# Moving expert routing into the sublayers ahead of it, and a step order of linear attention, in a decoder of four layers

## The chip, the cores and the metric

The kernel runs on one core of a Trainium2 chip. The metric is the device time of one execution in microseconds. PE is TensorE, DVE VectorE, ACT ScalarE, POOL GpSimd and SP the queue from which most transfers are issued.

## What is computed

A decoder of four layers with three sublayers each, on 16 sequences of 128 tokens with 256 features. Behind each sublayer stands `x = layernorm(x + f(x))`. Three of the twelve sublayers send tokens to experts, and one is linear attention; these matter here.

```python
# L0 attn: linear attention, 16 heads, 64 features (causal sums over earlier tokens)
q_prime = relu(einsum('bhld,hdm->bhlm', q, proj)); k_prime = relu(...)
out = (context / (norm[..., None] + 1e-06)) @ out_w + out_b
# L0 ffn: softmax attention over 16 sequences at a time, then 8 experts, the best 2
x1 = x + attn; hn2 = layernorm(x1, ln2_w, ln2_b)
rp = softmax(hn2 @ router_w.T); topw, topi = top_k(rp, 2)
y = einsum('tef,efh->th', gelu(einsum('th,ehf->tef', hn2, w1)) * gates[:, :, None], w2)
# L1 ffn: one expert of 8 per token, by the floor of a key
expert_idx = mod(floor(einsum('btd,d->bt', x, wr) + br), 8)
# L2 ffn: a shared expert on all tokens, and the best 2 of 8 by a sigmoid
shared_out = silu(xf @ sw1) * (xf @ sw3) @ sw2
s = sigmoid(xf @ router_w.T); _, topk_idx = top_k(s + router_bias, 2)
```

## The kernel before

Tokens lie on the 128 partitions, one sequence in each of 16 blocks of x. Four sequences are a group (`GROUPS` 4, `NB` 4), two are a half or pair. Each sublayer is one block of instruction streams, one per engine, written out by hand; `end_sublayer` is a barrier of all engines. Engines work through their streams in order and wait for each other by semaphores.

`l0_attn` runs 16 steps, one per sequence. In step k PE makes the scores of sequence k (`score`), the context of k - 1, every step one quarter of q and k for a coming half (`piece("qk", ...)`, list `made_in`), the turn of the context (`turn`), then the features of that same quarter (`features`), and beside them values, outputs or turns (`beside`). ACT copies q and k (`project_take`) and takes the features through Relu (`features_take`). DVE masks scores (`mask`), divides (`divide`), takes values or outputs (`values_take`, `output_take`, with the norm's statistics and every fourth sequence its root), and last a piece of the RWKV scan that is made ahead for layer 1 (`wkv.pieces_dve`). PE's features wait for the masks of step k, since both use the same PSUM banks.

`l0_ffn_attention` runs the second attention through `Heads16`: 16 steps and five more that drain it. Per step DVE takes maxima of scores (L453), adds them to q (L463), divides, and then does what `rest` gives: norms of coming and finished groups. POOL adds the residual base of a group (L1198) and normalises it (L275).

`l0_ffn_experts`, `l1_ffn` and `l2_ffn` use the class `Sparse`. Its parts: logits on PE (64 passes of 128x8); top-2 or floor on DVE; `count_pe` counts with two matmuls how many earlier tokens chose an expert; `slots_dve` makes from it each token's slot and, behind this, weights and a table of tiles; `run_pool` writes each sequence's rows to its slots in DRAM by indirect DMAs (L1343), one per sequence and choice; `run_sp` waits for table and scatters and then loads tile after tile of 256 slots with its expert's weights (L1322, L1324); `run_pe` turns a tile (L1372) and makes hidden (L160) and output (L169). There are 23, 15 and 23 tiles. Before `run_sp` SP issues the weights of the next sublayer (`prefetch`, L3448).

In `l1_attn`, ahead of `l1_ffn`, DVE works per group through maxima, context (L1976), residual and a second norm behind a gate (`second`, L1997); ACT normalises (L1890).

## Time and profile before

| | us |
|---|---|
| median of 3 runs | 3032.79 (3028.5 to 3034.46) |
| profiled execution | 3029.43, its span 3027.3 |
| `l0_attn`, by the windows | 30.7 to 226.5 |
| attention of the L0 ffn | 418.0 to 668.8 |
| its experts | 668.8 to 975.0 |
| `l1_attn` | 975.0 to 1161.8 |
| `l1_ffn` | 1161.8 to 1469.0 |
| `l2_ffn` | 1826.7 to 2092.0 |

| engine | busy us | share |
|---|---|---|
| PE | 2333.8 | 77% |
| DVE | 1541.4 | 51% |
| ACT | 932.7 | 31% |
| POOL | 803.1 | 27% |

Times in the rows count from the start of the span. The shares are means over sublayers with different limits, so the stage windows and the timelines at a stage's edges are read, not the shares. In a timeline row the two first numbers are start and length, and the bracket is how long the engine stood before, and for whom. PE passes of f32 count more than one per matmul.

### The profile page before, as it was taken

How to read it: one execution, taken by the hardware profiler on the slowest of the kernel's cores; microseconds unless marked ns; L12 is line 12 of the kernel's file. 1: busy time of each engine (PE TensorE's matmuls, PEld its weight loads, DVE VectorE, ACT ScalarE, POOL GpSimd, SP SyncE). 2: the span in 40 equal slices, each digit the busy share in tenths (PEclk: the TensorE clock that was granted, in tenths of full speed). 3: DMA queues.
4: the chain of work that ended last, by engine and by line, in shares of the span. 5: the costliest groups of instructions: out<-in, count | busy, mean ns of one | idle time of the engine just before them, and what ended most of it. 6: DMA issues, size and time to landing. Idle time of an engine off the chain costs nothing. (4 is left out here: it accounts for less than half of the span.)

```text
span 3027.3 us, 37468 instructions
## 1 busy us (share of the span) xinstructions
PE 2333.8 (77%) x14321; PEld 1552.7 (51%) x14366; DVE 1541.4 (51%) x2929; ACT 932.7 (31%) x1391; POOL 803.1 (27%) x596
## 2 busy tenths in 40 slices
PE   6878749871991881998467877995798896767998
PEld 5655536551881770887234664682344342344554
DVE  3664854442224544010664454234398989935454
ACT  3323313220110341221123331112666564423341
POOL 1121311214004002000201011203588889711221
PEclk9989969985995975999678997997899999978999
DMA  4116010003653002553100001372110101010000
GB/s 140 64 36 220 22 46 1 1 12 125 208 193 122 22 8 80 196 199 127 46 0 22 2 2 75 121 233 59 57 38 19 56 11 46 0 46 1 8 8 15
DMA packets 103792, 203.22 MB, mean 67 GB/s; under 512 B 8832, under 2 KB 79744, under 8 KB 97728
## 3 DMA queue, kind: packets, MB, share of 16 engines
q1 hardware_dynamic: 95936, 179.85, 17.7%
q0 software_dynamic: 7680, 20.98, 2.2%
q8 instruction: 116, 1.90, 0.3%
q14 instruction: 60, 0.49, 0.1%
HBM read 142.99 MB, written 57.80 MB: 66 GB/s over the span
## 5 line engine op out<-in xcount | busy, mean ns | idle before, releaser
L3068 POOL TENSOR_TENSOR l_attn_ring<-l_attn_ring,l_attn_c_rows 128x1024 f32<-128x1024 f32 x128 | 301.4, 2355 | 98.4 <-DVE l_attn_ring L2988 97.8
L2988 DVE TENSOR_TENSOR_SCAN l_attn_ring<-bank,l_attn_ring 128x512 f32<-128x512 f32 x256 | 299.1, 1210 | 20.3 <-ACT bank L2885 16.2
L2748 PE MATMUL bank<-l_attn_ring,identity 128*128 128x512 f32 x512 | 257.5, 626 | 54.7 <-POOL l_attn_ring L3068 41.6
L160 PE MATMUL bank<-x_features,weights 128*128 128x512 f32 x544 | 252.1, 610 | 9.2 <-DVE x_features L1151 4.4
L2885 ACT ACTIVATE bank<-l_attn_step,l_attn_minus_exp_a_log 128x508 f32<-128x508 f32 x256 | 174.0, 685 | 194.0 <-DVE l_attn_ring L2988 192.7
L2982 DVE TENSOR_TENSOR l_attn_ring<-l_attn_step_times_input,bank 128x1024 f32<-128x1024 f32 x128 | 153.6, 1200 | 79.7 <-POOL l_attn_step_times_input L3038 63.9
L2748 PEld LDWEIGHTS bank<-l_attn_ring,identity 128*128 128x128 f32 x512 | 97.1, 197 | 164.9 <-issue 100.8
L160 PEld LDWEIGHTS bank<-x_features,weights 128*128 128x128 f32 x544 | 105.0, 196 | 137.7 <-issue 131.0
L3251 PE MATMUL bank<-l_ffn_hidden_parts,l_ffn_sign_weights 128*128 128x512 bf16 x752 | 165.1, 379 | 0.8
L453 DVE TENSOR_REDUCE negmax_slots<-bank 128x16 f32<-128x2048 f32 x48 | 109.8, 2287 | 100.2 <-PE bank L345 99.8
L160 PE MATMUL bank<-l_ffn_tile_xT,l_ffn_tile_weights 128*128 128x256 f32 x664 | 151.2, 383 | 0.5 <-DVE l_ffn_tile_xT L1485 0.4
L169 PE MATMUL bank<-l_ffn_tile_weights,l_ffn_hidden 128*128 128x256 f32 x664 | 149.3, 379 | 0.0
L1350 POOL DMA_INDIRECT l_ffn_tile_weights<-expert_slots,l_ffn_slot_number x48 | 46.9, 978 | 372.6 <-DMA expert_slots<-l_ffn_tile_y 358.6
L169 PE MATMUL bank<-weights,x_features 128*128 128x256 f32 (+2 forms) x448 | 131.1, 448 | 12.3 <-PEq L122 10.6
L160 PEld LDWEIGHTS bank<-l_ffn_tile_xT,l_ffn_tile_weights 128*128 128x128 f32 x664 | 127.3, 192 | 18.6 <-DVE l_ffn_tile_xT L1485 0.7
L169 PEld LDWEIGHTS bank<-l_ffn_tile_weights,l_ffn_hidden 128*128 128x128 f32 x664 | 123.5, 190 | 15.4
L1343 POOL DMA_INDIRECT expert_slots<-x_tokens,l_ffn_slot_number x48 | 46.4, 967 | 291.2 <-DVE l_ffn_slot_number L1441 205.1
L3251 PEld LDWEIGHTS bank<-l_ffn_hidden_parts,l_ffn_sign_weights 128*128 128x128 bf16 x768 | 75.2, 98 | 89.9
L169 PEld LDWEIGHTS bank<-weights,x_features 128*128 128x128 f32 x448 | 94.1, 247 | 46.1 <-issue 36.5
L1416 ACT ACTIVATE l_ffn_hidden<-bank,l_ffn_tile_weights 128x256 f32<-128x256 f32 x120 | 50.4, 471 | 204.1 <-PE bank L160 204.1
L1485 DVE COPY l_ffn_tile_xT<-bank 128x512 f32<-128x512 f32 x38 | 26.2, 691 | 158.4 <-PE bank L1372 158.4
L151 PE MATMUL bank<-identity,x_tokens 128*128 128x128 f32 x160 | 34.1, 377 | 88.1 <-DVE x_tokens L199 88.1
(566 smaller groups left out, 4382.8 us busy)
## 6 DMA issues: line engine op xcount, KB each, us to landing
l_ffn_tile_weights<-l_ffn_experts SPq DMA_DIRECT2D x15, 2180.0 KB, 8.7
ffn_experts_tile_weights<-l_ffn_experts_experts SPq DMA_DIRECT2D x23, 1024.0 KB, 5.4
expert_slots<-zeros SPq DMA_DIRECT2D x8, 2048.0 KB, 13.4
l_attn_c_rows<-state_outputs SPq DMA_DIRECT2D x64, 256.0 KB, 3.2
l_ffn_tile_weights<-l_ffn_experts SPq DMA_DIRECT2D x23, 512.0 KB, 4.4
l_ffn_tile_x<-expert_slots SPq DMA_DIRECT2D x38, 256.0 KB, 2.8
expert_slots<-l_ffn_tile_y SPq DMA_DIRECT2D x38, 256.0 KB, 4.8
expert_slots<-zeros SPq DMA_DIRECT2D x1, 5888.0 KB, 28.3
```

The lines of the kernel that those rows point to most:

```text
L160: mm = pe.matmul(out, w[:, f, m * P:(m + 1) * P], src[:, f, :], start=start and f == 0, stop=stop and f == k - 1)
L169: mm = pe.matmul(out, srcT[:, f, seq(b)], w[:, f, :], start=start and f == 0, stop=stop and f == k - 1)
L453: nc.vector.reduce_max(net.negmax[k % 2][:, :, SHIFT_ROW].rearrange("p (t r) -> p r t", t=4), self.scores.rearrange("p r (t k) -> p r t k" ...
L1343: nc.gpsimd.indirect_dma_start(net.slots_dram, bass.IndirectOffsetOnAxis(ap=self.slot_no[k][:, b:b + 1], axis=0), source[:, b, :], None).t ...
L1350: nc.gpsimd.indirect_dma_start(self.rows[k][:, b, :], None, net.slots_dram, bass.IndirectOffsetOnAxis(ap=self.slot_no[k][:, b:b + 1], axis ...
L1416: ins = net.nc.scalar.activation(self.hidden[t % 2][:, m, :], bank[:, (m % 2) * TILE:(m % 2 + 1) * TILE], self.func, bias=self.b1(t, m))
L2748: mm = pe.matmul(net.banks[SUMS[j]][:], net.ident[:], ring[n % 4][:, j, :], start=s == 0, stop=s == STATES - 1)
L2885: nc.scalar.activation(by_seq(net.banks[DECAY[j]][:])[:, :, 1:], by_seq(dt[:, m, :])[:, :, 1:], ACT.Exp, scale=a[:, m * STATES + s:m * STA ...
L2982: tt(ring[n % 4][:], dtu[:, 2 * half_:2 * half_ + 2, :], net.banks[B_ROW[n % 2]][:].unsqueeze(1).broadcast_to([P, 2, T]), ALU.mult).then_i ...
L2988: nc.vector.tensor_tensor_scan(ring[n % 4][:, j, :], net.banks[DECAY[j]][:], ring[n % 4][:, j, :], 0.0, ALU.mult, ALU.add).then_inc(state_ ...
L3068: tt(ring[n % 4][:], ring[n % 4][:], c_row[:, n % STATES, :].unsqueeze(1).broadcast_to([P, 2, T]), ALU.mult).then_inc(out_ready, 1)
L3251: mm = pe.matmul(bank(m)[:], w1[:, k, m * P:(m + 1) * P], part[:, k, :], start=k == 0 and i == 0, stop=k == 7 and i == 2)
```

## The change

Five edits in one.

1. `l0_attn`: q and k of a quarter are made and copied one step ahead of its features (the first one ahead of the loop), and DVE's scan piece goes ahead of the takes.
2. A class `Routing` takes counts, slots, weights, table and scatters out of `Sparse`. The routing of the L0 ffn moves from the experts' sublayer into the attention's steps, by groups, in steps given by a table; the attention has 24 steps instead of 21. Logits are made with the router's 8 columns as weights and 512 tokens moving, so they come out as 8 rows of 512, which DVE copies to SBUF and PE turns back. POOL scatters group 0 ahead of the base of group 2, group 1 behind the base of group 3, groups 2 and 3 at the end.
3. `run_sp` loads the weights of tile 0 ahead of its wait for the scatters; the next sublayer's weights go behind the early tiles. ACT loads its Gelu table at the start.
4. The routing of `l1_ffn` moves into the tail of `l1_attn`, in rounds of 4, 4 and 8 sequences.
5. `l2_ffn`: logits as in 2, copied by ACT; PE turns them back behind the second of four gate-and-up pairs. Marks for the top-2 are in bf16; 16 chained additions replace the scan over sequences.

```diff
+ROUTE = {"logits": (9, 13, 17, 20), "shift": (10, 14, 18, 21), "choose": (11, 15, 20, 22), "mark": (12, 16, 20, 22), "place": (13, 17, 21, 23),
+         "weigh": (15, 19, 23, 23)}
+def logits_pe(pe, out, xT, router):
+    for f in range(FT):
+        mm = pe.matmul(out[0:EXPERTS, :], router[:, f, :], xT[:, f, :], start=f == 0, stop=f == FT - 1)
+    return mm
+def turn_logits_pe(pe, net, out, rows):
+    for b in range(NB):
+        mm = pe.transpose(out[:, b * EXPERTS:(b + 1) * EXPERTS], rows[0:EXPERTS, seq(b)],
+                          net.ident[0:EXPERTS, 0:EXPERTS])
+    return mm
...
 # l0_attn, PE
+                piece("qk", 1, 0)
...
-                    for m in made_in(k):
+                    for m in made_in(k + 1):
                         piece("qk", *m)
...
 # l0_attn, ACT
+                    for m in made_in(k + 1):
+                        project_take(*m)
                     for m in made_in(k):
-                        project_take(*m)
                         features_take(*m)
...
 # l0_attn, DVE
+                    wkv.pieces_dve(dve, chain, k)
                     for kind, i in beside(k):
...
-                    wkv.pieces_dve(dve, chain, k)
...
 # l0_ffn_attention, DVE, behind the norms of rest(k)
+                    for kind, do in (("place", place), ("shift", shift), ("choose", choose), ("mark", mark),
+                                     ("weigh", lambda of: route.weights_dve(chain, of_group(of)))):
+                        for of in routed_in(k, kind):
+                            do(of)
...
 # l0_ffn_attention, POOL
+                route.scatter_pool(pool, normed, of_group(0))
                 base(GROUPS - 2)
...
                 base(GROUPS - 1)
+                route.scatter_pool(pool, normed, of_group(1))
+                pool.wait_ge(x_ready, SEQUENCES)
+                for g in range(2, GROUPS):
+                    route.scatter_pool(pool, normed, of_group(g))
...
+    def sofar_dve(self, chain, of):
+        for n in range(of.start, of.stop):
+            chain(nc.vector.tensor_tensor(self.sofar[:, n + 1, :], self.sofar[:, n, :], self.mask[:, n, :], ALU.add))
...
 # Sparse.run_sp
+        early = min(self.rooms, self.x_rooms)
+        load_w(0)
+        sp.wait_ge(self.scattered, 16 * SEQUENCES * (self.rows_moved + self.top_k))
+        load_x(0)
+        for t in range(1, early):
+            load_x(t)
+            load_w(t)
+        prefetch(sp)
...
 # l1_attn, DVE
+                    if g == GROUPS - 1:
+                        dve.wait_ge(net.ready["l1_ffn"], 16)
+                        keys_of(0)
+                        choose(0)
                     divide(g)
                 second(GROUPS - 2)
+                place(0)
                 residual(GROUPS - 1)
                 turns.roots(chain, GROUPS)
+                keys_of(1)
+                choose(1)
                 second(GROUPS - 1)
                 turns.roots(chain, GROUPS + 1)
+                place(1)
+                keys_of(2)
+                keys_of(3)
+                choose(2)
+                place(2)
+                route.table_dve(chain)
...
 # l2_ffn, PE
                 for g in range(GROUPS):
-                    for b in range(NB):
-                        mm = project_tokens(pe, logits[:, g * NB + b, :], net.xT_all[:, g, :, :], b, router)
-                mm.then_inc(logits_in_psum, 1)
+                    logits_pe(pe, net.banks[ROWS_IN[g]], net.xT_all[:, g, :, :], router).then_inc(rows_in_psum, 1)
...
+                        if g == 0 and m == 1:
+                            turn_logits()
```

DVE in `l0_attn`, a step in which values are taken (`values_and_one`) and the scan piece is the quotient of the scans, between two masks (`l_attn_scores`). Before, and then after:

```order
L903 TENSOR_SCALAR l_attn_denominator<-bank 128x16
L904 RECIPROCAL l_attn_denominator<-l_attn_denominator 128x16
L905 TENSOR_TENSOR l_attn_context<-bank,l_attn_denominator 128x256
L873 TENSOR_TENSOR values_and_one<-bank,weights 128x32x16
L620 RECIPROCAL scans<-scans 128x4x128
L621 TENSOR_TENSOR quotient<-scans 128x512
L895 TENSOR_TENSOR l_attn_scores<-bank,causal_keep_kq 128x1024 x2
```

```order
L944 TENSOR_SCALAR l_attn_denominator<-bank 128x16
L945 RECIPROCAL l_attn_denominator<-l_attn_denominator 128x16
L946 TENSOR_TENSOR l_attn_context<-bank,l_attn_denominator 128x256
L658 RECIPROCAL scans<-scans 128x4x128
L659 TENSOR_TENSOR quotient<-scans 128x512
L914 TENSOR_TENSOR values_and_one<-bank,weights 128x32x16
L936 TENSOR_TENSOR l_attn_scores<-bank,causal_keep_kq 128x1024 x2
```

The two scan instructions moved ahead of the take that waits for PE.

POOL from the third group's work in `l0_ffn_attention` to the start of the experts' tiles; `normed` are the rows that are scattered to `expert_slots`. Before, and then after:

```order
L275 TENSOR_SCALAR normed<-normed,l_ffn_attention_x_mean_var,l_ffn_attention_x_rstd 128x256 x4
L1198 TENSOR_TENSOR x_tokens<-x_tokens,normed 128x1024
L275 TENSOR_SCALAR normed<-normed,l_ffn_attention_x_mean_var,l_ffn_attention_x_rstd 128x256 x4
L1198 TENSOR_TENSOR x_tokens<-x_tokens,normed 128x1024
L1077 UNCONDITIONAL_BRANCH
L122 ISA
L1597 UNCONDITIONAL_BRANCH
L1343 DMA expert_slots<-normed,l_ffn_experts_slot_number 22272x256 x32
```

```order
L275 TENSOR_SCALAR normed<-normed,l_ffn_attention_x_mean_var,l_ffn_attention_x_rstd 128x256 x4
L1483 DMA expert_slots<-normed,fn_experts_route_slot_number 22272x256 x8
L1301 TENSOR_TENSOR x_tokens<-x_tokens,normed 128x1024
L275 TENSOR_SCALAR normed<-normed,l_ffn_attention_x_mean_var,l_ffn_attention_x_rstd 128x256 x4
L1301 TENSOR_TENSOR x_tokens<-x_tokens,normed 128x1024
L1483 DMA expert_slots<-normed,fn_experts_route_slot_number 22272x256 x24
L1127 UNCONDITIONAL_BRANCH
```

Eight scatters stand ahead of the third group's base now, 24 behind the last, and all of them ahead of the sublayer's end.

SP at the start of `l0_ffn_experts`. Before, and then after:

```order
L3448 DMA weights<-l_attn 128x1540
L1319 TENSOR_LOAD l_ffn_experts_tile_table
L1319 ISA x2
L1321 TENSOR_LOAD l_ffn_experts_tile_table
L1321 ISA x2
L1322 ISA
L1322 DMA l_ffn_experts_tile_x<-expert_slots 128x2x256
L1324 REGISTER_ALU
L1324 DMA l_ffn_experts_tile_weights<-l_ffn_experts_experts 128x2048
```

```order
L1553 TENSOR_LOAD ffn_experts_route_tile_table
L1553 ISA x2
L1554 REGISTER_ALU
L1554 DMA l_ffn_experts_tile_weights<-l_ffn_experts_experts 128x2048
L1543 TENSOR_LOAD ffn_experts_route_tile_table
L1543 ISA x2
L1545 ISA
L1545 DMA l_ffn_experts_tile_x<-expert_slots 128x2x256
```

The next sublayer's weights are gone from the front, and a tile's weights stand ahead of its rows.

## Rows read from the trace of the kernel before

**Rows 1.** Windows, l0_attn: us, busy (instructions) PE PEld DVE ACT POOL, PEclk, DMA, GB/s

```profile
30.70:226.50 195.80, 154.79 (x1664) 125.05 (x1664) 124.20 (x222) 64.28 (x87) 32.80 (x34) 0.91 0.17 56
```

**Rows 2.** Timeline, l0_attn, a plain step: start, us, engine, line, op, out<-in, [idle before]

```profile
59.64 2.06 PE L773 MATMUL bank<-l_attn_features 64*128 64x128 f32 x32 [0.16 <-ACT l_attn_features L838]
...
62.63 1.99 PE L735 MATMUL bank<-x_features,weights 128*128 128x256 f32 x8
...
64.67 0.84 ACT L832 ACTIVATE l_attn_qk<-bank,weights 128x256 f32<-128x256 f32 x2 [1.31 <-PE bank L735]
...
65.61 1.15 PE L762 MATMUL bank<-l_attn_qk,weights 32*128 32x256 f32 x16 [0.54 <-issue]
...
68.83 2.55 PE L773 MATMUL bank<-l_attn_features 64*128 64x128 f32 x32 [2.08 <-ACT l_attn_features L838]
```

**Rows 3.** Timeline, l0_attn, steps that DVE's masks hold

```profile
79.53 0.69 DVE L873 TENSOR_TENSOR values_and_one<-bank,weights 128x512 f32<-128x512 f32 x1 [2.76 <-PE bank L169]
...
86.66 1.15 PE L762 MATMUL bank<-l_attn_qk,weights 32*128 32x256 f32 x16 [1.44 <-DVE l_attn_scores L895]
...
118.56 2.09 PE L762 MATMUL bank<-l_attn_qk,weights 32*128 32x256 f32 x16 [4.15 <-DVE l_attn_scores L895]
120.57 3.78 PE L169 MATMUL bank<-weights,x_features 128*128 128x256 f32 x8
```

**Rows 4.** Timeline, end of the L0 ffn's attention and start of its experts

```profile
638.06 4.84 POOL L275 TENSOR_SCALAR normed<-normed,ffn_attention_x_mean_var,l_ffn_attention_x_rstd 128x256 f32<-128x256 f32 x4 [2.44 <-DVEq L271]
...
648.83 1.88 PE L1088 MATMUL bank<-identity,normed 128*128 128x128 f32 x8
...
668.82 13.79 PE L169 MATMUL bank<-weights,x_features 128*128 128x8 f32 x64 [1.79 <-PEq L122]
...
696.78 1.22 POOL L1343 DMA_INDIRECT expert_slots<-normed,_ffn_experts_slot_number  x1 [35.61 <-DVE _ffn_experts_slot_number L1449]
...
704.57 0.18 DVE L1476 CAST l_ffn_experts_tile_table<-_ffn_experts_tile_expert 128x23 int32<-128x23 f32 x1
...
704.64 0.96 POOL L1343 DMA_INDIRECT expert_slots<-normed,_ffn_experts_slot_number  x1 [0.30 <-issue]
...
736.24 0.96 POOL L1343 DMA_INDIRECT expert_slots<-normed,_ffn_experts_slot_number  x1 [0.30 <-issue]
...
740.31 0.42 SPq L1322 DMA_DIRECT2D l_ffn_experts_tile_x<-expert_slots  x1
...
747.39 8.11 PE L160 MATMUL bank<-l_ffn_experts_tile_xT,ffn_experts_tile_weights 128*128 128x256 f32 x32
```

**Rows 5.** Timeline, end of l1_attn and start of l1_ffn

```profile
1151.77 1.29 DVE L1997 TENSOR_TENSOR l_attn_gate<-l_attn_gate,bank 128x512 f32<-128x512 f32 x2 [3.28 <-ACT l_attn_gate L1898]
...
1158.84 2.07 ACT L1890 ACTIVATE x_tokens<-x_tokens,l_attn_turn_shift,l_attn_turn_rstd 128x256 f32<-128x256 f32 x4 [5.13 <-DVEq L1648]
...
1161.84 1.23 DVE L2073 TENSOR_TENSOR residual_sum<-x_tokens,weights 128x1024 f32<-128x1024 f32 x1 [3.09 <-PEq L122]
...
1178.40 0.17 DVE L1441 CAST l_ffn_slot_number<-l_ffn_slot 128x16 int32<-128x16 f32 x1
...
1202.43 0.41 SPq L1322 DMA_DIRECT2D l_ffn_tile_x<-expert_slots  x1
...
1213.38 3.19 PE L160 MATMUL bank<-l_ffn_tile_xT,l_ffn_tile_weights 128*128 128x256 f32 x7
```

**Rows 6.** Timeline, PE in l2_ffn, and at the start of l3_attn (last row)

```profile
1826.72 13.79 PE L169 MATMUL bank<-weights,x_features 128*128 128x8 f32 x64 [1.67 <-PEq L122]
1840.36 16.36 PE L160 MATMUL bank<-x_features,weights 128*128 128x512 f32 x32
...
1877.15 13.90 PE L160 MATMUL bank<-x_features,weights 128*128 128x512 f32 x32
...
2092.82 9.55 PE L160 MATMUL bank<-x_features,weights 128*128 128x512 f32 x16 [1.67 <-PEq L122]
```

**Rows 7.** Groups by line, DVE, 418.0 to 668.8: count | busy, mean ns | idle before

```profile
L453 DVE TENSOR_REDUCE negmax_slots<-bank 128x16 f32<-128x2048 f32 x16 | 36.7, 2292 | 39.6 <-PE bank L345 39.4
```

## What the change will do

> **What bounds the kernel now.** I read the windows by stage first. The kernel is a row of sublayers with a barrier behind each, so a microsecond counts only if it lies on the chain inside one stage. In `l0_attn` PE is busy 154.79 of 195.80 us at a granted clock of 0.91, the other engines far less [rows 1]. The timelines then tell which wait ends last.
>
> In `l0_attn` a step is a ring: PE scores, makes q and k of the next half (1.99 us), ACT copies them (0.84 for the two copies), PE forms features (1.15), ACT takes these, and only then PE scores again. PE stands 0.54 us before the features because ACT's copy ends last, and 2.08 before the scores; score to score is 68.83 - 59.64 = 9.19 us [rows 2]. In other steps DVE's masks come last: DVE stands 2.76 us for PE's value matmuls, with scan work queued behind that wait, and PE then stands 1.44 us. Where DVE also makes a norm's root (two steps) PE stands 4.15 us, and behind this eight matmuls of 128x256 take 3.78 us against 1.99 and the features 2.09 against 1.15, about twice: the lower of the two clocks [rows 2, 3].
>
> In front of two expert stages PE does nothing for tens of us. In `l0_ffn_experts` the logits take 13.79 us, to 682.6; 14.2 us of DVE's routing later POOL starts its 32 scatters, at 696.78, and the last starts at 736.24. SP's first load goes at 740.31, PE's first hidden matmul at 747.39 [rows 4]. In `l1_ffn` the keys start at 1161.84, the slots are there at 1178.57, 16 scatters follow, and the first hidden matmul comes at 1213.38 [rows 5]. In `l2_ffn` routing lies beside the shared expert, and only its head, 13.79 us of logits, is open [rows 6].
>
> **The change, part by part.**
>
> *l0_attn.* q and k one step ahead take ACT's copy out of the ring: 0.54 us in each of some 14 steps, 7.5 us [rows 2]. Scan work ahead of the takes fills the 2.76 us that DVE stood for PE, so masks come earlier. I count five held steps with waits like 1.44; of what is left after the 0.54 I take 0.6 each, 3 us. In a root step the 4.15 us shrink by up to 2.76, some 2.5; and if the shorter wait no longer drops the clock, 1.8 + 0.9 come back too [rows 3]. I count half of that: 3.8 each, 7.5 for both steps. Sum **-18 us**. Bounds: -7 (the 0.54 alone) and -24 (all the clock back and all waits). It could cost something only if the takes, now behind the scans, came too late for PE; they have the 2.76 us to spare.
>
> *l0 routing, the gain.* The expert stage now begins with its tables made. Behind the attention stay the last group's logits, and the choice for groups 2 and 3. The logits of four groups are in size the row of 9.55 us (16 passes with 512 columns, cold), so 2.4 us a group [rows 6]; copy, turn and copy back add some 1.5. DVE's routing of 16 sequences took 14.2 us to the first scatter; now two groups, each a quarter as wide, stand behind each other, in instructions of which the shortest cost 0.18 [rows 4]: I take 13 (bounds 10 and 16). From 668.8, where the old stage began, the last eight scatters start at 668.8 + 3.9 + 13 = 685.7 and at (736.24 - 696.78) / 31 = 1.27 us each end by 697; those of groups 1 and 2 are behind POOL by then. The table, ready at 704.75, 8 us behind the first scatter before, now lies under the 10 us of scatters. With a barrier (0.9, from 1160.91 to 1161.84) and the old 7.1 us from first load to hidden (same bytes, weights first) hidden starts at 706, 41 us earlier [rows 4, 5].
>
> *l0 routing, the price.* The work moves into attention's steps: DVE's old routing and picks of 16 us become some 8 a group, an estimate from their count of 40 instructions at quarter width; 25 us for three groups. DVE stands 39.6 us before its 16 maxima, so a step has 2.5 us of room there, and most pieces (0.5 to 2.4 us) fit [rows 7]. PE's logits partly lie in its own waits. POOL's first eight scatters, 10.2 us, now stand ahead of the third group's base and normalise; that normalise ended at 642.9, PE needs its rows at 648.83: 6 us are free, so up to 4 may show [rows 4]. I take +5 (bounds 0 and +13). Sum **-36 us** (bounds -41 and -26).
>
> At the scatters a rule speaks against the change. POOL's first seven scatters, beside DVE's picks and table (to 704.75), are (704.64 - 696.78) / 6 = 1.31 us apart, the 25 behind them, with DVE idle, (736.24 - 704.64) / 25 = 1.26 [rows 4]. The Trainium skill, "SBUF — State Buffer", section "Who interferes with whom", says that DVE instructions with two SBUF inputs or in a two-port mode can block POOL. The trace shows next to none of it for these scatters; if it held for the last eight, under which the 6 us of table now lie, the time would be 6 us more by an estimate from the same rows, 2961 instead of 2955.
>
> *SP's order.* Weights of tile 0 go ahead of the wait for the scatters, the next stage's weights behind the early tiles. Both are used later than the tiles beside them; I cost it at nothing, hidden by the first tiles' 8 us of matmuls each. If that cover were gone, one tile's load would show, some 5 us.
>
> *l1 routing.* The old chain from keys to slots took 16.7 us, 9.9 of it eight passes over keys of 1.23 [rows 5]. Now half of the keys and of the choice is made inside attention. Behind the last normalise (1160.91) stay about one group's keys (2.5), the small instructions (6.8), and some 3 by which choosing the second round overruns DVE's wait of 3.28 and holds the last group: slots at 1173.3. Eight scatters instead of 16 end at 1184.6; barrier; first load 1186.2 against 1202.43, and the old 10.95 us to hidden give 1197.1 against 1213.38, -16. I take **-15.5** (bounds -17, and -10 if the other pieces do not fit into DVE's waits) [rows 5].
>
> *l2.* Logits of 13.79 become 9.55; the first gate-and-up group, 16.36 us with part at the low clock, comes nearer to a later group's 13.90; 16 small turns cost some 1.5: -4.2 - 2.5 + 1.5 = -5.2 us. The top-2 with bf16 marks is shorter, 16 chained additions are longer than the scan they replace; together between -2.5 and +3, I take nothing. **-5.5** (bounds -8 and -2) [rows 6]. Two more table loads of ACT lie under PE's 14 us.
>
> **Sum.** -18 - 36 - 15.5 - 5.5 = -75 from the profiled 3029.43: 2954.4. That run lies 3.4 under the median of 3032.79, so 2954 to 2958. I say **2955**.
>
> **Rivals.** (a) *Routing lengthens the attention.* Its step is a ring through DVE; where a norm's statistics already fill the room, pieces go on the ring. If half of the 25 us does, and POOL's scatters hold group 2, the stage loses 12 more: 2967. For it: the shift of two groups lies in steps that carry statistics too. Against it: 39.6 us of DVE standing in one place of the steps [rows 7]. (b) *The ring in `l0_attn` stays*: DVE's masks come last in every step, and q and k a step early only wait. The gain is 0 to 7: 2966 to 2973. For it: the 1.44 and 4.15 us are DVE's; against: the 0.54 is ACT's [rows 2, 3]. (c) *Everything fits*, all lower bounds: 2939. (d) *Slower, by the clock in `l0_attn`.* Behind a wait of 4 us PE's matmuls took twice as long [rows 3]. The change alters the small waits of each step. If it left PE at 1.2 GHz through the stage, its 154.79 us at 0.91, 141 at the full clock, become 282, and the stage 282 + 41 of waits, 127 more than before: 2955 + 18 + 127 = 3100. It decides from a mean clock of about 0.66, where the stage takes 57 us more than before and all other gains are gone. Against it: the change takes waits away, and waits of 0.54 and 1.44 left the clock up [rows 1 to 3]. (e) *It doesn't do what it says*: slots of group 1 come late, and POOL, which works in order, has 24 scatters instead of 16 behind the attention: +10, 2965.
>
> **Numbers.** Forecast, 2944 to 2962: 0.53. (a) 0.18, (b) 0.12, (c) 0.09, (e) 0.05, (d) 0.03. No more than 0.2 may be left out: the range goes from (c), 2938, to (a) and (b) together, 2980. A measurement of this kernel tells about 0.2%, 6 us, from no change; only (d) and a rest of many small losses reach that: faster 0.96, same 0.01, slower 0.03.
>
> **What would show it.** In the trace after: score to score in plain steps of `l0_attn` 8.6 to 8.8 us, PE's waits for masks in root steps under 2 us, the stage near 178 us. In the attention of the ffn DVE's waits before its maxima shrink while the 16 steps take at most 5 us more; the last scatter starts some 27 us behind the last x features, and hidden follows the first load by 7 us. In `l1_ffn` hidden starts 36 us behind `l1_attn`'s last normalise, not 52. In `l2_ffn` the first product ends 5 us earlier. I am wrong if the attention's steps stretch by more than 1 us each, if PE's clock in `l0_attn` falls under 0.9, or if the first tiles wait for weights.

## The result, and the profile after

The changed kernel takes 2960.11 us, the median of eight runs (2957.12 to 2962.79); the kernel before took 3027.61 beside it. The ratio is 0.9774, with a 95% interval of 0.9763 to 0.9784, so 67.5 us less. The forecast was 2955, range 2938 to 2980. The total is 5 us off, and part of that closeness is luck: inside, the term for the L0 routing was 7 too large, smaller misses of both signs cancel, and 4.1 us came in stages that the forecast had put at nothing. The profiled execution took 2961.22 us with a span of 2959.4; all times below are of its trace and of those of the experiments.

The same place in both traces, subtracted, gives each step's share (us, positions from the span's start):

| Place | before | after | so far | step | forecast |
|---|---|---|---|---|---|
| SP's issue at the start of `l0_xattn` | 226.50 | 209.51 | -17.0 | `l0_attn` -17.0 | -18 |
| SP's issue at the start of the L0 ffn's attention | 428.58 | 411.56 | -17.0 | 0 | 0 |
| last x features of that attention, end on DVE | 667.88 | 658.25 | -9.6 | price of the routing +7.4 | +5 |
| first hidden of the L0 experts | 747.39 | 701.53 | -45.9 | gain of the routing -36.2 | -41 |
| SP's issue at the start of `l1_attn` | 977.31 | 932.13 | -45.2 | tiles +0.7 | 0 |
| first hidden of `l1_ffn` | 1213.38 | 1155.36 | -58.0 | -12.8 | -15.5 |
| first matmul of `l2_ffn` | 1826.72 | 1769.29 | -57.4 | +0.6 | 0 |
| first tile of `l2_ffn`, PE's turn | 1943.39 | 1879.60 | -63.8 | -6.4 | -5.5 |
| end of the span | 3027.3 | 2959.4 | -67.9 | -4.1 | 0 |

**`l0_attn`.** The windows view of the changed kernel answers to [rows 1]. Its columns are the same:

```profile
30.90:209.50 178.60, 151.58 (x1664) 123.01 (x1664) 129.20 (x222) 64.27 (x87) 32.41 (x34) 0.92 0.19 62
```

The stage is 17 us shorter while PE's busy time fell by 3 only: waits went. The stage's length less PE's busy time, the time in which PE stood, is 27 us against 41. The timeline of PE shows a step that answers to [rows 2]:

```profile
118.83 2.06 PE L811 MATMUL bank<-l_attn_features 64*128 64x128 f32 x32
...
124.18 1.15 PE L800 MATMUL bank<-l_attn_qk,weights 32*128 32x256 f32 x16
...
127.58 2.06 PE L811 MATMUL bank<-l_attn_features 64*128 64x128 f32 x32
```

PE goes from features to scores with nothing in brackets, score to score in 8.75 us against 9.19. The root steps kept a wait. All engines' timeline at the first of them, against [rows 3]:

```profile
108.01 1.19 POOL L608 TENSOR_TENSOR exp_k_v<-exp_k,ctx_features 128x512 f32<-128x512 f32 x1 [30.87 <-ACT exp_k L596]
108.14 1.08 DVE L247 TENSOR_TENSOR l_attn_x_room<-l_attn_x_rstd 128x4 f32<-128x4 f32 x1
...
109.16 0.72 POOL L974 TENSOR_TENSOR x_tokens<-x_tokens,weights 128x256 f32<-128x256 f32 x1
...
109.26 0.65 DVE L248 SCALAR_TENSOR_TENSOR l_attn_x_room<-l_attn_x_room,l_attn_x_var 128x4 f32<-128x4 f32 x1
...
112.63 2.09 PE L800 MATMUL bank<-l_attn_qk,weights 32*128 32x256 f32 x16 [3.51 <-DVE l_attn_scores L936]
...
114.65 3.78 PE L169 MATMUL bank<-weights,x_features 128*128 128x256 f32 x8
...
153.87 1.15 PE L800 MATMUL bank<-l_attn_qk,weights 32*128 32x256 f32 x16 [3.32 <-DVE l_attn_scores L936]
```

Two instructions of DVE's root on 128x4 numbers take 1.08 and 0.65 us, where their neighbours of the same lines take 0.16. Both end within 0.03 us of the POOL operation that was running: 109.22 against 109.20, and 109.91 against 109.88. PE then waits 3.51 us, and the matmuls behind the wait run at the lower clock again (3.78 us). After the wait of 3.32 us at the next root step the features took 1.15 us, so there the clock stayed. The forecast counted two root steps; a third stands where the steps drain, and there PE waits 4.62 us (5.90 before). The change made the collision itself: in the kernel before, and in e2 below, where the scan stands behind the takes, nine instructions of L247's form in this stage took 0.16 us on average, as POOL's product, which waits for ACT's `exp_k` and with it for DVE's scan, came behind the root.

**The attention of the L0 ffn.** DVE's waits before its maxima, 39.6 us in [rows 7], fell by 4.7. The group view:

```profile
L454 DVE TENSOR_REDUCE negmax_slots<-bank 128x16 f32<-128x2048 f32 x16 | 36.6, 2291 | 34.9 <-PE bank L346 34.8
```

The same collision stands at the place where POOL's first scatters were put, by the timeline of POOL and DVE:

```profile
621.38 0.96 POOL L1483 DMA_INDIRECT expert_slots<-normed,xperts_route_slot_number  x1 [0.30 <-issue]
...
622.37 2.37 POOL L1301 TENSOR_TENSOR x_tokens<-x_tokens,normed 128x1024 f32<-128x1024 f32 x1
622.53 2.24 DVE L269 TENSOR_SCALAR l_ffn_attention_x_var<-ffn_attention_x_mean_var 128x4 f32<-128x4 f32 x1
```

POOL's base stands behind eight scatters without a gap, and DVE's instruction on 128x4 numbers lasts 2.24 us, to 0.03 us behind the end of the base.

**Behind the attention**, against [rows 4], the timeline of all engines:

```profile
658.40 3.20 PE L519 MATMUL bank<-x_features,weights 128*8 128x512 f32 x4 [1.07 <-DVE x_features L1222]
...
661.63 0.68 DVE L1216 COPY ctx_tokens<-bank 8x512 f32<-8x512 f32 x1 [3.38 <-PE bank L519]
...
668.13 0.17 DVE L1438 CAST xperts_route_slot_number<-l_ffn_experts_route_slot 128x4 int32<-128x4 f32 x1
...
669.08 0.96 POOL L1483 DMA_INDIRECT expert_slots<-normed,xperts_route_slot_number  x1 [7.61 <-DVE xperts_route_slot_number L1438]
...
688.06 0.96 POOL L1483 DMA_INDIRECT expert_slots<-normed,xperts_route_slot_number  x1 [0.30 <-issue]
...
692.69 1.28 ACT L227 ACT_TABLE_LOAD   x1 [23.80 <-PEq L122]
...
693.67 0.37 SPq L1554 DMA_DIRECT2D ffn_experts_tile_weights<-l_ffn_experts_experts  x1
...
701.53 2.08 PE L160 MATMUL bank<-l_ffn_experts_tile_xT,ffn_experts_tile_weights 128*128 128x256 f32 x4 [0.24 <-DVE l_ffn_experts_tile_xT L1658]
```

The slots of group 2 are there at 668.30, sixteen scatters run from 669.08 to 689.02 without a gap, and the next sublayer begins 3.67 us behind the last. Before the choice of group 2 DVE stands 3.38 us for PE's logits of group 3, which it has to copy.

**l1**, against [rows 5], the timeline of all engines:

```profile
1117.80 2.08 ACT L2045 ACTIVATE x_tokens<-x_tokens,l_attn_turn_shift,l_attn_turn_rstd 128x256 f32<-128x256 f32 x4 [7.96 <-DVEq L1787]
...
1129.32 0.17 DVE L1431 CAST l_ffn_route_slot_number<-l_ffn_route_slot 128x8 int32<-128x8 f32 x1
...
1139.12 0.96 POOL L1483 DMA_INDIRECT expert_slots<-x_tokens,l_ffn_route_slot_number  x1 [0.30 <-issue]
...
1143.99 0.34 SPq L1554 DMA_DIRECT2D l_attn_tile_weights<-l_ffn_experts  x1
1145.13 1.54 SPq L1545 DMA_DIRECT2D l_attn_tile_x<-expert_slots  x2
...
1155.36 1.22 PE L160 MATMUL bank<-l_attn_tile_xT,l_attn_tile_weights 128*128 128x256 f32 x2
```

From the last normalise (1119.88) to hidden are 35.5 us against 52.5. From the stage's start to that normalise are 187.75 against 183.60: the keys and choices inside the attention made it 4.2 longer. The first load goes 3.91 us behind the last scatter.

**l2**, against [rows 6], PE's timeline:

```profile
1769.29 9.27 PE L519 MATMUL bank<-x_features,weights 128*8 128x512 f32 x16 [1.93 <-PEq L122]
1778.48 7.13 PE L160 MATMUL bank<-x_features,weights 128*128 128x512 f32 x16
1785.55 1.16 PE L526 MATMUL bank<-identity,ctx_tokens 8*128 8x8 f32 x16
1786.64 7.13 PE L160 MATMUL bank<-x_features,weights 128*128 128x512 f32 x16
```

The logits take 9.27 us for 13.79, the first gate-and-up group 14.26 for 16.36, the turns 1.16. The last row of the table, -4.1, is 2.5 in the tiles of `l2_ffn` (90.26 us for 92.79; PE stood three times for a tile's rows, 1.5 us, and not once after) and 1.6 in the stages behind it. The forecast had put both at nothing; that the new order of SP's loads brings the 2.5 is likely, and no run tests it.

### The profile page after: what moved, and what is told of

Read it like the earlier page. It is cut to its first block and busy times, and to the rows that moved or that the text cites. A ratio compares the mean times of both kernels' runs of the same rounds, so it can differ in the third digit from the quotient of the medians.

```text
span 2959.4 us, 37547 instructions
## 1 busy us (share of the span) xinstructions
PE 2321.7 (78%) x14270; PEld 1532.0 (52%) x14315; DVE 1569.1 (53%) x3087; ACT 936.6 (32%) x1400; POOL 802.5 (27%) x596
## 5 line engine op out<-in xcount | busy, mean ns | idle before, releaser
L1639 ACT ACTIVATE l_attn_hidden<-bank,l_attn_tile_weights 128x256 f32<-128x256 f32 x120 | 50.3, 470 | 187.4 <-PE bank L160 187.4
L160 PE MATMUL bank<-l_attn_tile_xT,l_attn_tile_weights 128*128 128x256 f32 x480 | 108.0, 384 | 0.0
L169 PE MATMUL bank<-weights,x_features 128*128 128x256 f32 (+1 forms) x320 | 99.6, 469 | 8.4 <-PEq L122 6.7
L169 PE MATMUL bank<-l_attn_tile_weights,l_attn_hidden 128*128 128x256 f32 x480 | 105.9, 379 | 0.0
L160 PEld LDWEIGHTS bank<-l_attn_tile_xT,l_attn_tile_weights 128*128 128x128 f32 x480 | 92.5, 193 | 13.2 <-DVE l_attn_tile_xT L1654 0.3
L169 PEld LDWEIGHTS bank<-l_attn_tile_weights,l_attn_hidden 128*128 128x128 f32 x480 | 90.2, 190 | 11.7
L436 ACT ACTIVATE l_xattn_probs<-bank 128x2048 f32<-128x2048 f32 x32 | 60.1, 1877 | 103.9 <-PE bank L346 103.9
L3530 DVE TENSOR_TENSOR l_ffn_hidden_rest<-l_ffn_hidden_fp,l_ffn_hidden_part 128x512 f32<-128x512 f32 x32 | 30.0, 937 | 107.7 <-ACT l_ffn_hidden_fp L3501 85.5
L169 PEld LDWEIGHTS bank<-weights,x_features 128*128 128x128 f32 x320 | 65.0, 208 | 39.4 <-issue 30.0
L160 PE MATMUL bank<-l_ffn_experts_tile_xT,ffn_experts_tile_weights 128*128 128x256 f32 x368 | 85.0, 385 | 0.2 <-DVE l_ffn_experts_tile_xT L1658 0.2
```

The source lines that it names most:

```text
L160: mm = pe.matmul(out, w[:, f, m * P:(m + 1) * P], src[:, f, :], start=start and f == 0, stop=stop and f == k - 1)
L169: mm = pe.matmul(out, srcT[:, f, seq(b)], w[:, f, :], start=start and f == 0, stop=stop and f == k - 1)
L436: nc.scalar.activation(self.probs[k % 2][:].rearrange("p r t q -> p r (t q)"), self.shifted, ACT.Exp, scale=self.scale).then_inc(self.exp_ ...
L1639: ins = net.nc.scalar.activation(self.hidden[t % 2][:, m, :], bank[:, (m % 2) * TILE:(m % 2 + 1) * TILE], self.func, bias=self.b1(t, m))
```

## The experiments

All edits are against the changed kernel, shown from it to the experiment; each ratio is to the kernel before, measured beside it. One thing bounds how the single traces can be read: `l0_attn`, from SP's issue at its start to the next sublayer's, took 175.4 to 180.6 us in the eight traces in which its code was the changed kernel's. The spread is PE's clock: the stage's length less PE's busy time is 26.9 us in all eight, and the busy time goes from 148.4 to 153.7. The wait at the second root step is the same in all, 3.32 to 3.35 us. Behind it features and the eight matmuls took 1.15 and 2.0 us in three traces, at a granted clock of 1.00, about twice that in three others, e3 among them, at 0.50 to 0.51, and changed from one to the other in two, 0.63 to 0.65. The timeline of e3:

```profile
151.33 2.09 PE L800 MATMUL bank<-l_attn_qk,weights 32*128 32x256 f32 x16 [3.32 <-DVE l_attn_scores L936]
```

### l0_attn undone, and half undone

q and k back in their own step, and the scan behind the takes (e1), or the scan alone (e2):

```diff
 # e1: PE, and ACT alike; e2 leaves this as it is
-                    for m in made_in(k + 1):
+                    for m in made_in(k):
                         piece("qk", *m)
...
 # e1 and e2: DVE
-                    wkv.pieces_dve(dve, chain, k)
                     for kind, i in beside(k):
...
+                    wkv.pieces_dve(dve, chain, k)
```

> The changed kernel with the edit of l0_attn taken back (q and k again in the step of their features, scan piece again behind the takes), all else as changed. If the stage table of the two traces tells the edit's worth (the stage went from 195.8 to 178.6 us, and nothing later depends on it), this is 17 us slower than the changed kernel's 2960: 2977, 0.983 of before. Rival: part of the 17 us is the clock and would be given back or gained elsewhere; then 2968 to 2972.

> Only the scan piece goes back behind the takes; q and k stay one step early. By the prediction's split (7.5 us for q and k, 10.5 for the scans) the stage loses 9 to 10 us: 2969 to 2970, plain steps stay at 8.7 us, held steps wait for masks again (about 1.0 us, root steps over 4). Rival (b) of the prediction, masks come last everywhere and q and k a step early only wait: 2975 to 2977. Second rival, the ACT copy was all of it: 2960 to 2963.

e1 took 2977.46 us, ratio 0.9833 (0.9820 to 0.9846): the edit is worth 17.4 us. e2 took 2974.18, ratio 0.9825 (0.9811 to 0.9838): q and k a step early alone bring 3.3 us (medians of five runs each, 2973.7 to 2976.2 against 2975.1 to 2978.3), the scan's place, on top of them, 14.1. The waits of PE from 95 to 235 us say why. Columns: engine and line, what is waited for, us in total, times, longest. Of the changed kernel, then of e2:

```profile
PE bank L800 <- DVE l_attn_scores L936: 6.8, 2, 3.5
...
PE bank L824 <- DVE l_attn_scores L936: 4.6, 1, 4.6
```

```profile
PE bank L800 <- DVE l_attn_scores L936: 14.1, 6, 4.4
PE bank L824 <- DVE l_attn_scores L936: 5.9, 1, 5.9
```

With the scan behind the takes PE stands in six of these steps for DVE's masks, 14.1 us, as much as with the edit undone altogether (13.9 in e1). ACT's copy is no longer late there, and little is won by it: the masks come last instead. The forecast had put its 0.54 us into some 14 steps. The waits of the kernel before show it in six (the whole stage, 30 to 235 us):

```profile
PE bank L762 <- issue: 3.7, 6, 1.0
```

The windows view of e2's stage, from its first matmul to the next sublayer's, shows the same split without the clock. Its columns are those of [rows 1]:

```profile
31.18:223.73 192.55, 154.59 (x1664) 124.05 (x1665) 124.05 (x222) 64.27 (x88) 33.70 (x34) 0.90 0.17 57
```

PE stood 41.0 us before the change and in e1, 38.0 in e2 and 26.9 in the changed kernel: 3.1 us of waits go with q and k, 11.0 more with the scan, and the rest is PE's busy time. No run moves the scan alone, so what it would bring without q and k is open.

### l1's routing back in the next sublayer, with the weights ahead of the scatters or behind

e3 takes keys, choice, slots and scatters out of `l1_attn` and computes them at the start of `l1_ffn`, for all sixteen sequences at once. e10 is e3 with the first weights of `l1_ffn` behind the wait for the scatters, as before the change:

```diff
 # e3 and e10: l1_attn, DVE and POOL
-                        keys_of(0)
-                        choose(0)
...
-                for of in ROUNDS:
-                    pool.wait_ge(x2_ready, of.stop)
-                    route.scatter_pool(pool, net.x_all, of)
...
 # e3 and e10: l1_ffn, POOL
+                route.scatter_pool(pool, net.x_all, every)
                 experts.run_pool(pool)
...
 # e10: run_sp, in l1_ffn alone
-        load_w(0)
         sp.wait_ge(self.scattered, 16 * SEQUENCES * (self.rows_moved + self.top_k))
         load_x(0)
+        load_w(0)
```

> The routing of l1_ffn goes back into its own sublayer in one round (keys, choice, slots, 16 scatters behind the barrier; weights of tile 0 still ahead of the scatter wait, no scatter in l1_attn). If the move is worth what the traces show between the first hidden matmuls of l0 and l1, 12.8 us, this is 2973. But now the barrier of l1_attn has no scatters ahead of it and the 2180 KB of weights land under the scatters; if a barrier behind POOL's scatters costs some 3 us more than another, the loss is smaller: 2968 to 2970.

> l1's routing back in the next sublayer (as in the run e3_l1_routing_back), and there the first weights again behind the wait for the scatters. Theory: e3 was worth only 5.5 us against the changed kernel because with the routing back the weights ahead of the wait do save 5 to 6 us (they land under the 20 us of scatters); without that, the first hidden is 5 to 6 us later than in e3 and the run takes 2971 (e3 2965.6). Rival: the 6 us between before and e3 in this stage come from another part (the prefetch order, the block's end): then the run stays at 2966.

e3 took 2965.62 us, ratio 0.9799 (0.9785 to 0.9813), 5.5 more than the changed kernel, where its stage had gained 12.8. e10 took 2971.12, ratio 0.9827 (0.9809 to 0.9846), as expected by the theory and against its rival. The timeline of e3:

```profile
1112.42 2.07 ACT L2042 ACTIVATE x_tokens<-x_tokens,l_attn_turn_shift,l_attn_turn_rstd 128x256 f32<-128x256 f32 x4 [5.14 <-DVEq L1787]
1115.45 0.06 DVE L1394 MEMSET _ffn_route_chosen_so_far<- 128x4 uint32 x1 [3.12 <-PEq L122]
...
1139.56 0.34 SPq L1554 DMA_DIRECT2D l_ffn_tile_weights<-l_ffn_experts  x1
...
1153.24 0.96 POOL L1483 DMA_INDIRECT expert_slots<-x_tokens,l_ffn_route_slot_number  x1 [0.30 <-issue]
1156.38 1.55 SPq L1545 DMA_DIRECT2D l_ffn_tile_x<-expert_slots  x2
...
1161.54 1.92 PE L160 MATMUL bank<-l_ffn_tile_xT,l_ffn_tile_weights 128*128 128x256 f32 x4
```

Two things are to be seen. The weights go 14.6 us ahead of the last scatter's end and land under the scatters, so hidden follows the first load of x by 5.2 us; in e10 it follows by 12.1 (1154.36 to 1166.46). That edit, which I had costed at nothing, is worth 5.5 us by the medians, 7.5 by the two traces (hidden at 230.88 and 238.39 us from the stage's start), where scatters stand in the same sublayer, and nothing where a barrier already stands behind them (e9 below). And the barrier behind `l1_attn`, with no scatters ahead of it, ends 0.96 us behind the last normalise (1114.49 to 1115.45), not 3.91.

### The last scatters of l1 behind the barrier

```diff
 # l1_attn, POOL: only the rows below 12
-                    route.scatter_pool(pool, net.x_all, of)
+                    route.scatter_pool(pool, net.x_all, of, 12)
...
 # l1_ffn, POOL
+                net.routing.rows_pool(net.x_all, 12, SEQUENCES)
                 experts.run_pool(pool)
```

> The only edit: in l1 the scatters of sequences 12 to 15 are issued in the next sublayer's POOL stream, behind the barrier, no longer in front of it. Theory: the barrier between sublayers ends some 3.9 us after POOL's last scatter because POOL must finish its transfers first, and what the first hidden waits for is the weights' load behind the barrier. With the last four scatters behind it the barrier ends some 4 us earlier (about 1140 instead of 1144), the first weights with it, and the first hidden starts 3 to 4 us earlier: about 2956.5. Rival: the barrier's cost is fixed and follows DVE's table, or the last scatters now end later than the weights: 2959 to 2962.

It took 2956.81 us, ratio 0.9773 (0.9758 to 0.9787), not told apart from the changed kernel in the total. Its trace shows the mechanism, and a limit I had not seen:

```profile
1136.19 0.96 POOL L1487 DMA_INDIRECT expert_slots<-x_tokens,l_ffn_route_slot_number  x1 [0.30 <-issue]
1140.66 0.96 POOL L1487 DMA_INDIRECT expert_slots<-x_tokens,l_ffn_route_slot_number  x1 [3.51 <-issue]
1140.90 0.34 SPq L1558 DMA_DIRECT2D l_attn_tile_weights<-l_ffn_experts  x1
...
1144.45 0.96 POOL L1487 DMA_INDIRECT expert_slots<-x_tokens,l_ffn_route_slot_number  x1 [0.30 <-issue]
1151.88 1.55 SPq L1549 DMA_DIRECT2D l_attn_tile_x<-expert_slots  x2
```

POOL's next instruction comes 3.51 us behind its last scatter, by the barrier. The weights go 6.2 us earlier from the stage's start (205.62 us against 211.86), more than the theory's 4, but SP's wait for the last four scatters ends 6.5 us behind POOL (1145.41 to 1151.88), against 2.2 in e3 (1154.20 to 1156.38). In e8 their rows move beside a load of 2180 KB that was issued 4.5 us before the last of them ended; that this is the reason is likely and not tested by itself. From the stage's start hidden comes 1.6 us earlier (221.64 against 223.23), not 3 to 4; the whole of `l1_attn` and `l1_ffn` is 3.0 shorter (476.28 against 479.26).

### x ahead of the weights

```diff
-        load_w(0)
         sp.wait_ge(self.scattered, 16 * SEQUENCES * (self.rows_moved + self.top_k))
         load_x(0)
+        load_w(0)
```

> The only edit against the changed kernel: each experts stage loads its first tile of x ahead of its first weights again (behind the wait for the scatters), the late load of the next sublayer's weights stays. In the changed kernel the barrier in front of both stages already ends behind the last scatter, so that the order can matter only by the two loads' places in the queue. Theory: the first hidden waits for both; x first brings the turn about 1 us earlier and the weights 1 us later, 2959 to 2961. Rival: the weights' own landing decides in l1 (2.2 MB a tile), then l1's first hidden is 1 us later.

2961.50 us, ratio 0.9786 (0.9767 to 0.9806): no difference. From the stage's start hidden stands at 223.35 us, against 223.23. PE's first turn comes 7.0 us earlier (214.33 against 221.33), the second stands 7.00 us for its rows, which are loaded behind the first weights, and PE does both turns ahead of hidden.

### l2's logits back

```diff
-                    logits_pe(pe, net.banks[ROWS_IN[g]], net.xT_all[:, g, :, :], router).then_inc(rows_in_psum, 1)
+                    for b in range(NB):
+                        mm = project_tokens(pe, logits[:, g * NB + b, :], net.xT_all[:, g, :, :], b, router)
+                mm.then_inc(logits_in_psum, 1)
```

> l2_ffn makes its logits as before (64 passes of 128x8, sigmoid ahead of the silus), all else as changed. Theory: logits 13.8 instead of 9.3 us, first gate-and-up at the low clock again for longer, minus 1.2 us of turns: 5 to 6.5 us slower, 2965 to 2966.5. Rival: the first part of the stage runs at the lower clock in either form and only the 4.5 us count, with the 1.2 us given back: 2963.

2969.38 us, ratio 0.9808 (0.9795 to 0.9821): 9.3 more, above both expectations. In the trace the head of `l2_ffn`, from its first matmul to the first tile, is 117.59 us against 110.31, 7.3 more: logits 13.79 for 9.27, the first gate-and-up group 17.02 for 14.26, and the matmuls behind the counts 9.79 for 8.70. The theory had the logits and the clock and left out the last of these. The other 2 us lie outside this head, in stages whose code is the same (0.5 ahead of it in the trace, 1.1 behind), and have no explanation here.

### What lengthens the attention and its tail

e5 moves the first scatters, e6 has ScalarE copy the rows of logits:

```diff
 # e5: l0_ffn_attention, POOL
-                route.scatter_pool(pool, normed, of_group(0))
                 base(GROUPS - 2)
...
+                route.scatter_pool(pool, normed, of_group(0))
                 base(GROUPS - 1)
...
 # e6: the list of pieces that ACT takes, and its copy
-                        lambda name: name[0] in "kq" or name[0] in "hcx" and name[2] == 0, ROUTED_STEPS)
+                        lambda name: name[0] in ("k", "q", "logits") or name[0] in "hcx" and name[2] == 0, ROUTED_STEPS)
+                    if kind == "logits":
+                        return nc.scalar.copy(key_rows[0:EXPERTS, :], src[0:EXPERTS, :])
```

> The only edit: in the L0-ffn attention POOL's four scatters of group 0 move from ahead of the second group's base to behind its normalise, ahead of the base of group 3. Theory: the changed kernel's attention runs 7.1 us longer because POOL's scatters stand in front of the base operation that DVE's features of the next step wait for, and because POOL's late base and a DVE operation then hold each other (2.24 us instead of 0.72). Then the run is 1.5 to 2.5 us shorter than the changed kernel (about 2958) and the DVE operation at L269 is back at 0.7 us. Rival: the attention is longer because DVE itself has more work (keys, slots); then the time stays within 0.5 us of 2960 and the idle only moves.

> The only edit: ScalarE instead of VectorE copies the 8 x 512 rows of the logits out of PSUM in the L0-ffn attention. Theory that DVE's own added work makes the attention longer: 0.7 us a group comes off DVE in the steps that are bound by DVE, 1.5 to 2 us in all, about 2958. Rival: DVE waits at these places anyway (for POOL's base), then the time stays within 0.5 us of 2960.

e5 took 2956.89 us, ratio 0.9779 (0.9760 to 0.9797), e6 2958.92, ratio 0.9780 (0.9765 to 0.9795): neither total can be told from the changed kernel's. The stage can: from the attention's start to SP's first load of the experts the changed kernel takes 282.11 us, and e7 and e8, which don't touch it, 282.05 and 281.94. In e5 it is 279.98, in e6 278.73. The timeline of e5, POOL and DVE:

```profile
617.67 2.35 POOL L1301 TENSOR_TENSOR x_tokens<-x_tokens,normed 128x1024 f32<-128x1024 f32 x1 [28.87 <-DVEq L1264]
```

```profile
619.34 0.71 DVE L269 TENSOR_SCALAR l_ffn_attention_x_var<-ffn_attention_x_mean_var 128x4 f32<-128x4 f32 x1
```

The base no longer stands behind scatters and starts 1.7 us earlier from the attention's start (209.11 against 210.81); DVE's instruction still ends with it, but stands 0.71 us instead of 2.24 and is done 1.7 us earlier. So moving the scatters is worth 2.1 us of the stage. In e6 the attention keeps its length (last x features at 246.06 against 245.88 us), against what was expected: DVE waits there anyway. Its 3.4 us come behind the attention, where DVE's queue no longer holds the choice of group 2 behind the copy of group 3's logits:

```profile
662.70 0.75 DVE L1402 TENSOR_TENSOR erts_route_chosen_so_far<-erts_route_chosen_so_far,xperts_route_chosen_mask 128x8 bf16<-128x8 bf16 x4
```

```profile
666.42 0.96 POOL L1485 DMA_INDIRECT expert_slots<-normed,xperts_route_slot_number  x1 [3.74 <-DVE xperts_route_slot_number L1440]
```

Group 2's scatters start 254.03 us from the attention's start, against 257.52, and the whole chain of sixteen with them.

### POOL behind the roots

```diff
 # l0_attn, POOL
                 for k in range(STEPS):
+                    g, b = divmod(k - 7, NB)
+                    if b == 0 and 0 <= g < GROUPS - 1:
+                        pool.wait_ge(rstd_ready, g + 1)
                     wkv.product_pool(pool, k)
```

> The only edit: in l0_attn POOL's product of a step with a root waits until DVE's root chain of that step is done. Theory: PE's remaining waits of 3.3 to 4.6 us at the three root steps (I forecast under 2) come from DVE operations of the root chain stretched by POOL operations at the same time (L247 1.08, L248 0.65 us); kept apart, these waits fall by about 1 us each, 2 to 3 us in all, about 2957.5. Rival: the root chain itself is too long for the step; then the waits stay and POOL's wait costs nothing or a little: 2959 to 2961.

2959.72 us, ratio 0.9781 (0.9765 to 0.9796): the total shows nothing. The trace shows what was asked:

```profile
105.61 0.16 DVE L247 TENSOR_TENSOR l_attn_x_room<-l_attn_x_rstd 128x4 f32<-128x4 f32 x1
...
106.30 1.18 POOL L608 TENSOR_TENSOR exp_k_v<-exp_k,ctx_features 128x512 f32<-128x512 f32 x1 [31.67 <-DVEq L271]
...
108.69 1.41 PE L800 MATMUL bank<-l_attn_qk,weights 32*128 32x256 f32 x16 [2.11 <-DVE l_attn_scores L936]
```

Kept apart, DVE's instruction takes 0.16 us where it took 1.08, and PE waits 2.11 and 1.97 us in the two steps that had 3.51 and 3.32. The third root step keeps its 4.6; there no instruction was stretched. What is left of the wait fits the root chain itself. The windows view of e7's stage:

```profile
31.57:204.17 172.60, 147.32 (x1664) 119.60 (x1665) 129.07 (x222) 64.32 (x88) 32.38 (x34) 0.94 0.20 64
```

In this trace and in e11's, which has the edit too, `l0_attn` takes 172.6 and 174.9 us, both under the 175.4 of the shortest trace without it. PE stands 25.3 and 24.2 us, where it is 26.9 in all eight traces without the edit. So the collision is shown, and so is a gain of 1.7 to 2.7 us of waits; the rest by which these two stages are shorter is PE's clock, which may fall either way in another run.

### All four together

e5 to e8 in one kernel.

> The four edits e5 to e8 together in the changed kernel: POOL's scatters of group 0 behind the normalise, logits' rows taken by ScalarE, POOL behind the roots in l0_attn, l1's last four scatters in the next sublayer. Theory: the stage differences seen in their traces add: 2 to 5 in l0_attn, 2.1 in the attention, 3.5 in the routing's tail, 3.0 in l1, so 10 to 13 us off: 2947 to 2951. Rival: l0_attn's part was a chance of the clock and gains in front of the scatters are taken back by POOL: 2953 to 2956.

2946.25 us (2943.77 to 2946.97), ratio 0.9740 (0.9721 to 0.9758), clear of the changed kernel's 0.9763 to 0.9784: 10 us less by the ratios, 14 by the two spans. Against the changed kernel's trace `l0_attn` is 3.7 us shorter (2.7 of it waits), the attention and the way to the first hidden 5.3 (5.6 expected), `l1_attn` and `l1_ffn` together 2.8 (3.0). The rest of the 14.2 between the two spans lies in stages that no edit touches, and I have no test of it. This is the fastest version here.

## Why the prediction was right, and where it was not

**`l0_attn`, -18, measured -17.0 (e1: -17.4).** The sum held, its make-up did not. The step that failed is "0.54 us in each of some 14 steps, 7.5 us": alone it brought 3.3 (e2), under the lower bound of 7 that I gave it. I had read the 0.54 in one plain step; it stood in six, 3.7 us, and in the others the masks came last. The scan's place, which I gave 10.5, brought 14.1. Rival (b), in which the masks come last and q and k a step early only wait, nearly describes e2 and would have been the result without the scan's move. Score to score came as forecast (8.75). The waits in root steps did not fall under 2 us: 3.51, 3.32 and 4.62. The 2.5 us that I took off each were 0.6, 1.1 and 1.3, as the moved scan lets POOL's product meet the root; e7, which keeps them apart, has 2.11 and 1.97 in the first two. The clock dropped behind one of these two, and I had counted half of that. This is luck: with the same waits other traces show it behind both.

**L0 routing, the gain, -41, measured -36.2.** The mechanism held, and four sizes were off. The barrier: I took 0.9 us from a place where no scatter stood ahead of it; behind scatters it took 3.67, so 2.8. From the sublayer's first instruction to SP's first load 0.98 us passed, which the forecast left out. From first load to hidden 7.86 for 7.1. And the last scatter ended 30.8 us behind the last x features, where the forecast (697 less 667.9) had 29.1; its own 685.7 and eight scatters of 1.27 give 28.0. Its terms add up to 704, not to the 706 that it states, so that 2 us of slack hid as much of the miss. I had let the last eight scatters gate, with groups 1 and 2 "behind POOL by then"; it was sixteen in a chain that group 2's slots started, and these were late by 3.5 us through DVE's wait for the logits of group 3 (e6). That the table hides under the scatters held.

**The price, +5, measured +7.4**, inside its bounds. I had named POOL's scatters ahead of the base as up to 4 us; e5 shows 2.1. DVE's pieces were smaller than the 25 us I took: its busy time in the attention rose from 108.5 to 125.7, by 17.2. Its waits before maxima shrank by 4.7 us only; those before it adds to q went from 37.9 to 29.8, those before x features from 35.7 to 30.3. That the stage grew at all is rival (a) in a small part. PE's busy time rose too, from 201.9 to 208.6 us, so PE's own logits and turns may be in the remaining 5.3 as well as DVE's pieces. I have no run that takes them apart.

**l1, -15.5, measured -12.8.** The way from normalise to hidden lost 17.0 us, 35.5 us as forecast (36). The misses in it cancel: slots 9.6 us behind the normalise, without the 3 that I had put there for the overrun, and the barrier and load 3 us more. The overrun came ahead of the normalise instead, 4.2. Of the 12.8, 5.2 can be had with the routing left where it was: e3's first hidden stands 230.88 us behind the stage's start, that of before 236.07. This is the loads' order (without it, in e10, hidden stands at 238.39, 2.3 us behind the kernel before, which no run explains), and the two gains stand in for each other.

**SP's order, at nothing.** For the first tile's loads that held in the changed kernel as it is (e9). The reason was wrong: not the tiles' matmuls hide it, the barrier behind the scatters leaves nothing to win. For the later tiles of `l2_ffn` it may have missed 2.5 us of gain, see above.

**l2, -5.5, measured -6.4 (7.3 in e4's trace).** Logits, turns and the shorter first group came near the rows; the forecast left out the matmuls behind the counts, 8.70 us for 9.35.

**The clock rival, (d),** did not come: the clock granted in `l0_attn` was 0.92, and 0.91 to 0.93 in the eight traces of its code.

**The rule.** I set the Trainium skill, "SBUF — State Buffer", section "Who interferes with whom", against POOL's scatters. The last sixteen, beside DVE's choices, picks and table, started 669.08 to 688.06, 1.27 us apart: no stretch, so the 6 us priced for it did not come. By the same section of the Trainium skill, where a DVE instruction with two SBUF inputs or in a two-port mode meets a POOL instruction that reads SBUF, the one that issues second is blocked for the other's whole instruction. The trace agrees: L247, L248 and L269 start 0.10 to 0.16 us behind a POOL operation and end within 0.03 us of its end. That L269, which reads one tensor, is in a two-port mode is not shown. I had asked it of the scatters only, and not of the steps where a root meets POOL's tensor operations.

## What to carry to other kernels

When two waits meet in a ring, removing the one that the profile names shows the other at almost the same time: count in how many steps each ends last, not in one, and cost the pair. Here one half alone was worth 3.3 us of 17; the other half alone was not run. Moving work ahead of a barrier also moves what the barrier waits for: take its price from a place with the same kind of work ahead of it. A tiny operation that lasts as long as another engine's large one is a collision; look for it behind a new order, which may have made it. Where the clock moves a stage's length from run to run, compare the length less PE's busy time.

## What the runs showed of the hardware

- A DVE instruction on 128x4 numbers lasted to the end of the POOL tensor operation that it met, within 0.03 us: 1.08, 0.65 and 2.24 us. The same instructions took 0.16 us where they met none (e7), and the third took 0.71 us where it started 1.67 us into the operation (e5).
- From the end of POOL's last indirect DMA to the first instruction that the trace shows behind the barrier were 3.67 us (L0, on ACT), 3.91 (l1, on SP) and 3.51 (e8, on POOL), but 0.96 from ACT's last instruction to DVE's first where no such DMA stood ahead (e3). What POOL does in these 3 us is not shown.
- Indirect writes of POOL that move beside a load of 2180 KB were reported done 6.5 us behind POOL's last issue, and 2.2 us behind it where that load had been issued 14.6 us before the last of them ended (e8, e3).
- Behind one and the same wait of PE, 3.32 to 3.35 us, the clock granted for its next 24 matmuls was 1.00 in three traces of the same code, 0.50 to 0.51 in three, and 0.63 to 0.65 in two.
